# The chain's normalisation: centring and scaling per tile on GpSimd, bias in the weights

**Trace summary.** How to read it: one execution, slowest core, us unless ns; L and a number is a source line. 1 busy time by engine, 2 the same in 40 slices (tenths; PEclk the granted TensorE clock), 3 DMA queues, 4 the chain that set the end, 5 groups by cost and what they waited for, 6 DMA issues and landing times.

```text
span 1864.2 us, 39526 instructions
## 1 busy us (share of the span) xinstructions
PE 1577.8 (85%) x10393; PEld 1269.4 (68%) x10393; DVE 1541.3 (83%) x5562; ACT 1210.6 (65%) x2556; POOL 1318.3 (71%) x1164
## 2 busy tenths in 40 slices
PE   3664199999999999999999999676549979999998
PEld 2553177777777777777777777565447768989986
DVE  5998999999999999999999999599993523444539
ACT  3775387777777778777777777277613335556652
POOL 3775377777877778877778777467647777755564
PEclk9998599999999999999999999899957999999999
DMA  9200000000000000000000000000021222222264
GB/s 267 84 0 1 1 1 0 0 0 0 0 0 0 0 0 0 0 0 0 0 0 0 0 0 0 0 2 0 8 89 52 67 76 83 87 75 71 69 189 127
DMA packets 81988, 62.84 MB, mean 34 GB/s; under 512 B 12752, under 2 KB 71120, under 8 KB 81936
## 3 DMA queue, kind: packets, MB, share of 16 engines
q1 hardware_dynamic: 72848, 43.48, 8.4%
q0 software_dynamic: 9088, 18.76, 3.0%
HBM read 28.89 MB, written 33.32 MB: 33 GB/s over the span
## 4 chain that ended last, share of the span: by engine, by line
DVE 39%; issue 27%; POOL 16%; PE 14%; ACT 2%; SPq 1%; DMA 1%; DVEq 1%; POOLq 0%; ACTq 0%
DVE cst L523 19%; POOL rows_in L1019 6%; DVE TH L515 6%; PE ps L1180 4%; PE ps L1169 4%; DVE vd L537 4%; POOL rows_out L1262 3%; POOL rstd L321 2%; POOL spare L338 2%; DVE X L1307 2%; PE ps L662 1%; DVE ps L507 1%; DVE vdd L546 1%; POOL nr L331 1%; POOL spare L330 1%
## 5 line engine op out<-in xcount | busy, mean ns | idle before, releaser
L662 PE MATMUL ps<-WT,GTr 128*128 128x128 f32 x3840 | 559.0, 289 | 0.0
L662 PEld LDWEIGHTS ps<-WT,GTr 128*128 128x128 f32 x3840 | 467.3, 192 | 109.6 <-issue 109.6
L639 POOL TENSOR_TENSOR vr<-vvar,half 128x16 f32<-128x16 f32 x120 | 348.0, 2900 | 190.7 <-DVE vvar L556 190.7
L644 POOL TENSOR_TENSOR wide<-wide,vr 128x512 f32<-128x512 f32 x360 | 418.9, 1191 | 9.4
L596 ACT ACTIVATE wide<-TH 128x512 f32<-128x512 f32 x480 | 307.3, 640 | 169.4 <-PE ps L675 86.9
L523 DVE BATCH_NORM_STATS2 cst<-wide 128x6 f32<-128x128 f32 x1920 | 411.9, 274 | 2.0 <-ACT wide L596 2.0
L675 PE MATMUL ps<-ident,wide 128*128 128x128 f32 x1920 | 297.3, 278 | 95.3 <-POOL wide L644 91.6
L601 ACT COPY GTr<-ps 128x512 f32<-128x512 f32 x480 | 281.5, 587 | 77.5 <-PE ps L675 77.4
L515 DVE TENSOR_TENSOR TH<-ps,TH 128x512 f32<-128x512 f32 x480 | 322.5, 672 | 0.0
L675 PEld LDWEIGHTS ps<-ident,wide 128*128 128x128 f32 x1920 | 221.9, 142 | 117.9 <-issue 53.2
L590 ACT ACTIVATE TH<-ps 128x512 f32<-128x512 f32 x480 | 285.7, 595 | 10.5 <-DVE ps L507 10.5
(11 more groups left out here) (186 smaller groups left out, 2338.2 us busy)
## 6 DMA issues: line engine op xcount, KB each, us to landing
small<-rows_in SPq DMA_DIRECT2D x78, 130.0 KB, 2.2
rows_in<-empty SPq DMA_DIRECT2D x2, 4940.0 KB, 20.1
X<-in_x SPq DMA_DIRECT2D x8, 512.0 KB, 7.4
wide<-rows_out SPq DMA_DIRECT2D x16, 256.0 KB, 5.3
spare<-rows_out SPq DMA_DIRECT2D x16, 256.0 KB, 4.8
out<-X SPq DMA_DIRECT2D x16, 256.0 KB, 2.3
rows_out<-cap,ydst POOLq DMA_INDIRECT x156, 2.3
spare<-in_L_ffn_W1p SPq DMA_DIRECT2D x8, 256.0 KB, 5.5
```

The lines of the kernel that those rows point to most:

```text
L639: nc.gpsimd.tensor_tensor(vr[:, k, :], vvar[:, k, :], half[:, 0:16], ALU.pow).then_inc(fs["pow"], 1)
L644: nc.gpsimd.tensor_tensor(gg, gg, vr[:, k, lo:hi].unsqueeze(2).broadcast_to([P, hi - lo, C]), ALU.mult).then_inc(fs["scaled_p"], 1)
L662: last = nc.tensor.matmul(ps[:, j, i * C:(i + 1) * C], GTr[:, 4 * r + j, i * P:(i + 1) * P], WT[:], start=False, stop=(i == 3), skip_group ...
```

**Old kernel.**

- median of the runs: 1869.14 us
- the profiled execution: its span: 1864.2 us
- 300 to 1170 us (inside the chain), 870 us: VectorE busy: 869.75 us
- the same stretch: TensorE / GpSimd / ScalarE busy: 827.82 / 694.95 / 681.20 us
- granted TensorE clock in that stretch: 1.00
- constant's matmul L660, x480: mean 386 ns
- vdd L546 on VectorE, 128x16, x120: mean 173 ns
- first and last start of L639, x120: 212.8 and 1170.0 us

**Computes.**

```
def step(h, _):
    h = h + 0.01 * jnp.tanh(h)
    h = h * jax.nn.sigmoid(h)
    h = _layernorm(h, ln_w, ln_b)          # (h - mean) * rsqrt(var + 1e-5) * w + bias
    h = jnp.einsum('bsc,dc->bsd', h, W) + b
    return (h, None)
```

**Change tried.** The weights' mean column is still subtracted, but the linear bias no longer enters by a matmul: the weights carry it, spread as a constant over the C columns, and the copy of the transposed tile adds SHIFT = C ** -0.5 to every element, whose sum over the columns times that constant is the bias. GpSimd now subtracts the mean as well, so that a row's sum before the shift is zero: each of the 16 tiles has a tensor_scalar of 128x128 that adds -mean and multiplies by the power, both scalars per row, in place. VectorE's share of the scaling is gone, and the variance is kept as C times itself; VectorE works out -mean for 16 tiles (vnm) in place of vv. The transposes of a group wait for that group's four tensor_scalars.

```diff
+SHIFT = C ** -0.5
...
-POOL_SCALES = 14
...
                                                    fmv[:, t, 0:1], frh[:, t:t + 1], ALU.subtract, ALU.mult)
                 last.then_inc(fs["z0"], 1)
 
-            def slot(L, r, hps=True, lag1=True, lag2=True, firsts=False):
+            def slot(L, r, hps=True, lag1=True, firsts=False):
 
                 def hp(j):
                     v.wait_ge(fs["tanh"], L * 4 + (j + 1))
...
                     v.wait_ge(fs["bn"], M * 16 + 16)
                     nc.vector.tensor_tensor(vd[:, k, :], f6[:, :, 1], f6[:, :, 4], ALU.subtract).then_inc(fs["var"], 1)
                     nc.vector.tensor_tensor(vs2[:, k, :], f6[:, :, 2], f6[:, :, 5], ALU.add).then_inc(fs["var"], 1)
-                if lag2:
-                    v.wait_ge(fs["pow"], L - 1)
-                    gg = GG[:, (r - 2) % 4].rearrange("p j (t c) -> p (j t) c", t=4)[:, POOL_SCALES:16, :]
-                    nc.vector.tensor_tensor(gg, gg, vr[:, r % 2, POOL_SCALES:16].unsqueeze(2).broadcast_to([P, 16 - POOL_SCALES, C]),
-                                            ALU.mult).then_inc(fs["scaled_v"], 1)
-                if lag1:
                     v.wait_ge(fs["var"], M * 5 + 1)
-                    nc.vector.tensor_tensor(vdd[:, k, :], vd[:, k, :], vd[:, k, :], ALU.mult).then_inc(fs["var"], 1)
-                    v.wait_ge(fs["var"], M * 5 + 2)
-                    nc.vector.tensor_scalar(vv[:, k, :], vs2[:, k, :], 1.0 / C, EPS, ALU.mult,
-                                            ALU.add).then_inc(fs["var"], 1)
+                    nc.vector.scalar_tensor_tensor(out=vdd[:, k, :], in0=vd[:, k, :], scalar=C / 4, in1=vd[:, k, :],
+                                                   op0=ALU.mult, op1=ALU.mult).then_inc(fs["var"], 1)
+                    if not (isinstance(M, int) and M < 2):
+                        v.wait_ge(fs["scaled"], M * 4 - 4)
+                    nc.vector.scalar_tensor_tensor(out=vnm[:, k, :], in0=vd[:, k, :], scalar=0.5, in1=f6[:, :, 1],
+                                                   op0=ALU.mult, op1=ALU.subtract).then_inc(fs["var"], 1)
                 if hps:
                     bn(L, 1 - k, r, 0)
                 if lag1:
                     v.wait_ge(fs["var"], M * 5 + 4)
-                    if not (isinstance(M, int) and M < 2):
-                        v.wait_ge(fs["pow"], M - 1)
-                    nc.vector.scalar_tensor_tensor(out=vvar[:, k, :], in0=vdd[:, k, :], scalar=0.25, in1=vv[:, k, :],
-                                                   op0=ALU.mult, op1=ALU.add).then_inc(fs["var"], 1)
+                    nc.vector.scalar_tensor_tensor(out=vvar[:, k, :], in0=vs2[:, k, :], scalar=C * EPS, in1=vdd[:, k, :],
+                                                   op0=ALU.add, op1=ALU.add).then_inc(fs["var"], 1)
                 if hps:
                     hp(2)
                     bn(L, 1 - k, r, 1)
...
             for L in range(SETS):
                 if L + 2 < SETS:
                     chain_stats(v, L + 2)
-                slot(L, L, lag1=L >= 1, lag2=L >= 2, firsts=L < SETS - 1)
+                slot(L, L, lag1=L >= 1, firsts=L < SETS - 1)
             with v.Fori(1, ITERS) as it:
                 for r in range(SETS):
                     slot(it * SETS + r, r)
             slot(NS, 0, hps=False)
-            slot(NS + 1, 1, hps=False, lag1=False)
 
             for gidx in range(G):
                 v.wait_ge(fs["z"], 4 * NS - 4 * SETS + gidx + 1)
...
             def copy(M, r, j):
                 a_.wait_ge(fs["tr"], M * 4 + (j + 1))
 
-                nc.scalar.copy(GTr[:, 4 * r + j, :], ps[:, 4 + j, :]).then_inc(fs["gt"], 1)
+                nc.scalar.activation(GTr[:, 4 * r + j, :], ps[:, 4 + j, :], ACT.Copy, bias=SHIFT).then_inc(fs["gt"], 1)
 
             def slot(L, r, lag2=True, ahead=True):
 
...
             def slot(M, r):
                 k = r % 2
                 p.wait_ge(fs["var"], M * 5 + 5)
-                if not (isinstance(M, int) and M < 2):
-                    p.wait_ge(fs["scaled_v"], M - 1)
-                    p.wait_ge(fs["scaled_p"], M * 3 - 3)
                 nc.gpsimd.tensor_tensor(vr[:, k, :], vvar[:, k, :], half[:, 0:16], ALU.pow).then_inc(fs["pow"], 1)
                 p.wait_ge(fs["pow"], M + 1)
-                for j in range(3):
-                    lo, hi = 4 * j, (4 * j + 4 if j < 2 else POOL_SCALES)
-                    gg = GG[:, r].rearrange("p j (t c) -> p (j t) c", t=4)[:, lo:hi, :]
-                    nc.gpsimd.tensor_tensor(gg, gg, vr[:, k, lo:hi].unsqueeze(2).broadcast_to([P, hi - lo, C]),
-                                            ALU.mult).then_inc(fs["scaled_p"], 1)
+                p.nop(nofuse=True)
+                for j in range(4):
+                    for i in range(4):
+                        t = 4 * j + i
+                        gg = GG[:, r, j, i * C:(i + 1) * C]
+                        last = nc.gpsimd.tensor_scalar(gg, gg, vnm[:, k, t:t + 1], vr[:, k, t:t + 1], ALU.add, ALU.mult)
+                    last.then_inc(fs["scaled"], 1)
 
             for L in range(SETS):
                 slot(L, L)
...
                     t_.wait_ge(fs["out"], (L - NS - 1) * 4 + j + 1)
                 else:
                     t_.wait_ge(fs["hp"], (L - 1) * 4 + (j + 1))
-                nc.tensor.matmul(ps[:, j, :], ones3[:], vrow[:], start=True, stop=False, skip_group_check=True)
                 for i in range(4):
                     last = nc.tensor.matmul(ps[:, j, i * C:(i + 1) * C], GTr[:, 4 * r + j, i * P:(i + 1) * P], WT[:],
-                                            start=False, stop=(i == 3), skip_group_check=True)
+                                            start=True, stop=True)
                 last.then_inc(fs["z"], 1)
 
             def tr(M, r, j):
-                if j < 3:
-                    t_.wait_ge(fs["scaled_p"], M * 3 + (j + 1))
-                else:
-                    t_.wait_ge(fs["scaled_p"], M * 3 + 3)
-                    t_.wait_ge(fs["scaled_v"], M + 1)
+                t_.wait_ge(fs["scaled"], M * 4 + (j + 1))
                 if not (isinstance(M, int) and M < 1):
                     t_.wait_ge(fs["gt"], (M - 1) * 4 + (j + 1))
                 for i in range(4):
...
             link(nc.vector.reduce_sum(fsum[:, 0:1], fWw[:], AX.X))
             link(nc.vector.reduce_sum(fsum[:, 1:2], fWl[:], AX.X))
             link(nc.vector.tensor_scalar(fmean[:], fsum[:, 0:1], 1.0 / C, None, ALU.mult))
-            link(nc.vector.tensor_scalar(fWc[:], fWw[:], fmean[:], HS, ALU.subtract, ALU.mult))
-            link(nc.vector.tensor_scalar(v3[:, 3:4], fsum[:, 1:2], fb_c[:], HS, ALU.add, ALU.mult))
-
...
+            link(nc.vector.tensor_scalar(fWc[:], fWw[:], fmean[:], HS / SHIFT, ALU.subtract, ALU.mult))
+            link(nc.vector.tensor_scalar(fv[:], fsum[:, 1:2], fb_c[:], HS / (C * SHIFT), ALU.add, ALU.mult))
+            link(nc.vector.tensor_scalar(fWc[:], fWc[:], fv[:], None, ALU.add))
             v.wait_ge(s_prepT, 5)
-            nc.vector.tensor_copy(WT[:], ps[:, 0, 0:C])
-            for i in range(4):
-                last = nc.vector.tensor_copy(vrow[:, i * C:(i + 1) * C], ps[0:3, 1, 0:C])
-            last.then_inc(s_ready, 1)
-
-        PREP = 5 + 10 + 14 + 1
+            nc.vector.tensor_copy(WT[:], ps[:, 0, 0:C]).then_inc(s_ready, 1)
+
+        PREP = 5 + 10 + 8
 
         def prep_tensor(t_):
             t_.wait_ge(s_id, 1)
```

More of the change, by code:

```diff
@@ L96, in build_program @@
         WT = sb("WT", [P, C])
[L97 to L100, removed]
+        fv = sb("fv", [P, 1])
         Wr_s = sb("Wr_s", [P, E])
@@ L158, in build_program @@
         vdd = sb("vdd", [P, 2, 16])
-        vv = sb("vv", [P, 2, 16])
+        vnm = sb("vnm", [P, 2, 16])
         vr = sb("vr", [P, 2, 16])
@@ L180, in build_program @@
         fs = {k: sem(f"f_{k}") for k in
-              "st1 st2 ve rs rh z0 z tanh hp silu bn var pow scaled_p scaled_v tr gt out".split()}
+              "st1 st2 ve rs rh z0 z tanh hp silu bn var pow scaled tr gt out".split()}
         es = {k: sem(f"e_{k}") for k in
@@ L699, in prep_vector @@
             nc.vector.memset(half[:], -0.5).then_inc(s_c, 1)
-            nc.vector.memset(ones3[:], 1.0).then_inc(s_c, 1)
             v.wait_ge(s_w1, 16 * 5)
@@ L731, in prep_vector @@
             link(nc.vector.tensor_scalar(fmean[:], fsum[:, 0:1], 1.0 / C, None, ALU.mult))
-            link(nc.vector.tensor_scalar(fWc[:], fWw[:], fmean[:], HS, ALU.subtract, ALU.mult))
-            link(nc.vector.tensor_scalar(v3[:, 3:4], fsum[:, 1:2], fb_c[:], HS, ALU.add, ALU.mult))
[L735 to L742, removed]
-            v.wait_ge(s_prepT, 5)
-            nc.vector.tensor_copy(WT[:], ps[:, 0, 0:C])
-            for i in range(4):
-                last = nc.vector.tensor_copy(vrow[:, i * C:(i + 1) * C], ps[0:3, 1, 0:C])
-            last.then_inc(s_ready, 1)
-        PREP = 5 + 10 + 14 + 1
+            link(nc.vector.tensor_scalar(fWc[:], fWw[:], fmean[:], HS / SHIFT, ALU.subtract, ALU.mult))
```

(8 more changed lines are left out.)

**Outcome.** Slower: a run takes 11.4% more time than it did.

| | before | after |
|---|---|---|
| median of the runs | 1869.14 us | 2082.84 us |
| span of the profiled execution | 1864.2 us | 2080.4 us |
| last start of the power (first: 212.8 in both) | 1170.0 us | 1396.6 us |
| one slot, (last - first) / 119 | 8.04 us | 9.95 us |

The changed kernel takes 1.114 times as long (95% interval 1.1125 to 1.1157): 214 us more. All of it arises in the chain. The power of GpSimd starts first at 212.8 us in both traces and last 226.6 us later than before; draining the last slots then gives 10 us back, since the last of the final adds on VectorE now starts 15 us after it and no longer 26 us. From there to the end the two traces run alike.

A forecast was written before the change was run, and what follows sets the result against it. Long two-input GpSimd instructions blocking VectorE bound the old kernel; then GpSimd limits: 2.97 + 4.2 us gives a 7.15 us slot, 0.85 x 120 = 102 us less, minus 16 for delays: 1869 - 86 = 1783 us, range 1730 to 1865.

The forecast's parts named there:

- the price of one tensor_scalar: GpSimd's scaling in the chain: 0.26 us estimated per 128x128 instruction, from a one-input select of 0.29 us; sixteen make 4.2 us.
- the predicted 7.15 us: Chain slot with GpSimd as the limit: its power, 2.97 us, plus sixteen tensor_scalars, 4.2 us; before, 8.00 us.
- the mechanism: In the chain, all centring and scaling moves to GpSimd, which becomes the limit at 7.15 us per slot.
- the break-even: GpSimd's price per instruction at which the slot stays 8.00 us: (8.00 - 2.97) / 16 = 0.31 us.
- a chance of 0.77: Whole kernel: the chance given to faster, beside 0.04 for within 0.2% and 0.19 for slower.
- The slower side, 1966 us: Chain: at L644's pace, 0.365 us per instruction, GpSimd needs 8.81 us per slot, 97 us more; slower had chance 0.19.
- VectorE's waits: Chain: long two-input GpSimd instructions block VectorE's vd and vs, 703.20 to 705.30; removing most blocking saves 2.10 us, less 0.2.
- What VectorE and TensorE would then allow, 6.7 us and 6.1 us a slot: Chain: VectorE needs about 6.7 us without L542; TensorE loses the constant's matmul, 1.5 us of 7.6 us busy.

**Why the prediction was wrong.**

**The main cause.** The changed kernel is 214 us slower because GpSimd now spends 2.90 + 0.18 + 6.83 = 9.91 us in every slot of the chain, where a slot took 8.04 us before. The sixteen tensor_scalars of 128x128 that centre and scale a set follow each other every 0.43 us, and 0.305 to 0.32 us of that is a price of each instruction, whether it has 64, 128 or 512 columns. With the same elements in four instructions of 128x512 (three tiles in four then get another tile's scalars) the kernel took 1666.75 us; in thirty-two of 128x64, with nothing left out, it took 2683.13 us. The change pays mostly for the count of its instructions, not for the work in them.

**The step that failed: the price of one tensor_scalar.** The prediction said that no row showed this instruction on GpSimd, took the nearest, a one-input select of 128x128 that lasts 0.29 us, assumed that instructions in a queue overlap a little, and set 0.26 us. It measured 0.43 us: one lasts 0.447 us, and the overlap is 0.02. Sixteen times the difference of 0.17 is 2.7 us per slot, and turns the predicted 7.15 us into the measured 9.9. With 0.43 us in the prediction's own sum, 2.97 + 16 x 0.43 = 9.85 us per slot, 1.85 us x 120 more than before gives about 2090 us, and 2083 was measured. So the mechanism (GpSimd becomes the limit, the slot is its power plus sixteen instructions) was right, and the one term that was a guess decided the sign. The prediction had also put the break-even at 0.31 us per instruction; a break-even so close to an unmeasured price is no ground for a chance of 0.77.

The select resembled another form. With constants in place of the two scalars per row an instruction of 128x128 lasted 0.30 us, like the select, but even these started only every 0.36 us, with GpSimd idle between them and not overlapping, and the kernel took 1969.24 us.

**The slower side, 1966 us, was too low as well.** For its slower case the prediction took the price of the two-input multiply before the change, 0.14 us fixed and 1.76 ns per element, so 0.365 us for 128. The tensor_scalar is cheaper per element, 0.83 to 0.97 ns, and dearer per instruction, 0.305 to 0.32 us. At 128 elements the fixed part outweighs the other. Reading a price per element off wide instructions of another kind and carrying it to narrow ones hides just that part. The Trainium skill, "GPSIMD Engine Reference", section 4.1, calls one-input work on GpSimd roughly line rate. Taken as one element in each cycle of the 1.2 GHz of its section 1, that is by estimate 0.83 ns per element, and the price per element here agrees; the rule names no fixed part.

**VectorE's waits: right.** The prediction held that VectorE set the slot before because its small operations of 128x16 between the statistics and the variance waited for the ends of GpSimd's long two-input instructions. In the changed kernel the first two of them (vd and vs) fell from 0.67 and 1.50 us in the slot that the prediction read to 0.17 and 0.18. With the scaling put back to four two-input multiplies of 128x512, they rose again to 0.57 and 1.07 us, and GpSimd, with 7.1 us of work in a slot, waited 83.8 us for VectorE in the whole run, against 4.8 us in the changed kernel. The Trainium skill, "Advanced Engine Details and Errata", section "GPSIMD Details", has GpSimd share a read and a write interface with VectorE, in conflict with VectorE's instructions of two SBUF inputs. vd and vs are of that kind: their times beside the multiplies agree with it, and inside the 2.90 us of GpSimd's power they show no such conflict.

**What VectorE and TensorE would then allow, 6.7 us and 6.1 us a slot: not contradicted.** With the four instructions of 128x512 a slot took (982.7 - 213.8) / 119 = 6.46 us, so VectorE needs less than the 6.7 us, and TensorE no more than 6.46. Removing the constant's matmul was not tried by itself.

**What it was not.** With the scaling put back to the two-input multiplies alone, and the centring left out, the kernel took 1834.17 us against 1868.61 us: the other parts of the change, taken together, do not cost time. Nor did VectorE draw the tensor_scalars out in the changed kernel: it was idle for over a third of the 870 us from 300 to 1170 us, yet the shortest of the 1920 lasted 437 ns and the median 447. The granted TensorE clock fell from 1.00 to 0.86 of full speed in the stretch from 300 to 1170 us, that is, part of the time at the lower of its two levels (1.2 of 2.4 GHz), while TensorE, busy 613.67 of these 870 us and before 827.82, waited for GpSimd. This is a consequence: GpSimd's power waited 4.8 us for others in the whole run. With four instructions per slot the clock was 1.00 again. Moving a quarter of the tiles to VectorE took 176 us off, of 206 expected from GpSimd's count alone.

**What stays open.** The fixed part is not taken apart. What holds the instructions with constants 0.36 us apart, when each lasts 0.30 us, the profile does not name; the 0.37 us of the 128x64 instructions is close to it, so narrower tiles might not follow the same line. Why one scalar with one operation took longer, 0.58 us (the kernel 2379.94 us), is not known.

**What to carry to other kernels.**

Price an instruction on GpSimd as a fixed part plus a part per element, for that very instruction: splitting work into tiles of 128 columns buys centring and scaling with per-row scalars at 0.43 us a tile, where a two-input multiply over 512 columns with broadcast scalars, which only scales, takes 4.04 / 16 = 0.25 us a tile. When a change makes one engine the limit, and its new instruction is in no trace, compute the price at which the change breaks even first, and let the chances follow from how well the price is known. The engine that was relieved gives nothing back while the engine that took the work needs longer than the old slot: here VectorE was busy 551.17 / 870 of 9.95 us, that is 6.3 us per slot, where it had been busy for all of 8.04 us.

**What the runs showed of the hardware that I had not expected.**

- A tensor_scalar on GpSimd with one scalar per row and one operation starts every 0.58 us at 128x128, one with two scalars and two operations every 0.43 us, and one with two constants every 0.36 us.
- A wait between the two engines can fall on either. With four tensor_scalars of 128x512 per slot, VectorE's vd, vs, vdd and vnm (from 700.05 us) ran at 0.17 to 0.19 us each, and the GpSimd instruction that started at 700.09 took 0.95 us where the one before took 0.78. VectorE's vvar, which started at 701.25 inside the next one (from 701.02), took 0.56 us: it ended at 701.81, and the GpSimd instructions at 699.34 + 2.46 = 701.80. In both cases the side that had started later was drawn out. The same shows with twelve tiles on GpSimd: vd at 701.18 took 0.17 us, and GpSimd's instruction from 701.21 took 0.53 and not 0.45.
- Not every GpSimd instruction holds VectorE up. In the changed kernel vd and vs ran at 0.17 and 0.18 us inside the 2.90 us of GpSimd's power.
